# Context attention: stacked keys and queries loaded twice by one transfer each, second batch's keys moved ahead of the query stores

## The chip, the cores and the metric

The kernel runs on one core of one Trainium2 chip. The metric is the device time of one execution in microseconds (us). The engines are named as in the profile: PE (matmul) with PEld (its weight load), DVE (vector), ACT (scalar), POOL (GpSimd) and SP (the queue that issues most DMAs).

## The reference, cut

Two layers of a gated transformer block run over eight batches of 100 tokens with 256 features; the context has 361 rows a batch. The change lies in the cross attention of the second layer, with 16 heads of 16 features.

```python
def _L1_xattn_ref(x1, x2, wq, wk, wv, wo, bo):      # x1: (8, 100, 256), x2: (8, 361, 256)
    q = (x1 @ wq.T).reshape(b, n, HEADS, HEAD_DIM).transpose(0, 2, 1, 3)
    k = (x2 @ wk.T).reshape(b, m, HEADS, HEAD_DIM).transpose(0, 2, 1, 3)
    v = (x2 @ wv.T).reshape(b, m, HEADS, HEAD_DIM).transpose(0, 2, 1, 3)
    dots = jnp.einsum('bhnd,bhmd->bhnm', q, k) * SCALE
    attn = jax.nn.softmax(dots, axis=-1)
    out = jnp.einsum('bhnm,bhmd->bhnd', attn, v)
    out = out.transpose(0, 2, 1, 3).reshape(b, n, DIM)
    return out @ wo.T + bo

x = x + tanh(g_xattn[0]) * _L0_xattn_ref(layernorm(x), ctx, ctx, mask, ...)   # one head
x = x + tanh(g_ffn[0])   * _L0_ffn_ref(layernorm(x), ...)                     # 16 experts, top 1
x = x + tanh(g_xattn[1]) * _L1_xattn_ref(layernorm(x), ctx, ...)              # the stage of the change
x = x + tanh(g_ffn[1])   * _L1_ffn_ref(layernorm(x), ...)                     # self attention, 8 experts
```

## The kernel before

Each engine has a program of its own, written out by hand, and semaphores order them. Everything stands in `build`; the SP program is the function under `@block.sync` (L413), the POOL program the one under `@block.gpsimd` (L621). PE's instructions are recorded through a helper, so that most matmuls have line L1553.

**The stacks.** In the context attention the scores of a head are one matmul. Its weights are `q4`, its moving operand `k4`, both with 128 partitions. Keys and queries are each held as a high and a low part (`kx[:, b, 0]` and `kx[:, b, 1]`, likewise `qx`), and a matmul over 128 partitions sums the products of the parts. For that the partitions of `k4[b % 2]` hold, for even and odd heads (index `odd`), both parts (`l`) of the 16 features, and all of that twice (index `r`): 2 x 2 x 2 x 16 = 128 rows. A row of `k4` is 8 heads by `CEV` = 362 columns; a load takes half of it, 4 heads, 5,792 bytes. `q4[:, b % 2]` likewise holds each part of the queries twice, with zeros in the rows of the other parity; a row is 8 heads by 100 tokens, 3,200 bytes. Both stacks have two buffers, by `b % 2`.

**How they are filled.** ACT and DVE write the parts to `kx` and `qx`. POOL stores a batch's keys to `kx_dram` (`store_k`, L701 to L705, two stores a batch, semaphores `c_kst0` and `c_kst1`), SP stores the first four batches' queries to `qx_dram` (`store_first_q`, L545 to L551, semaphore `c_qst0`). SP then loads them back in the layout of the stacks: `load_k(b, part)` (L520 to L530) with four loads of 32 partitions, `load_q(b)` (L532 to L541) with eight loads of 16 partitions. The copies are loads of their own: for keys, `r` takes the same source rows to another place.

```python
for odd in range(2):
    for r in range(2):
        at = 64 * odd + 2 * DH * r
        sp.dma_start(k4[b % 2][at:at + 2 * DH, cut].bitcast(f32),
                     kx_dram[b, odd].rearrange("l (d h) c -> (l d) h c", d=DH)[:, cut])
```

**Waits.** `load_k(b, part)` waits for the stores of the batch's keys (L521) and, from batch 2 on, until the shifted scores (below) of half of batch b - 2 have been read from the buffer (`c_st`, L523). `load_q(b)` waits from batch 2 on for all of batch b - 2 (L534). SP issues in the order of the program: keys of batch 0; `store_first_q(0, 1)`, the queries of batch 0; a wait for these four stores (L556); `load_q(0)`; `store_first_q(1, 4)`; `load_k(1, 0)` and `load_k(1, 1)`; a wait for the stores (L561); `load_q(1)`; then for each later batch `load_k(b, 0)`, `load_q(b)`, `load_k(b, 1)` (L563 to L568), and weights of the last layer after batch 3 (L569 to L578).

**PE's order.** PE first computes keys, values and queries of the first batches, and then runs over 32 groups t of four heads (L1956 to L1972): for each it does `shifted_scores(t, j)` for three blocks of keys, and between them `scores` of the group two ahead. `scores(n)` waits for `c_k4` at the first head of each half batch (L1924) and for `c_q4` at the first head of a batch (L1926). PE executes in order: while `scores` waits, all behind it waits, the weighted values and the parts of other stages put between (`bank6_part`) too. After `scores(n)` the maximum of each head is taken on DVE (L1322), POOL turns it into a diagonal (L722), and ACT takes the exponential of the shifted scores (L989).

**Pieces of rows.** Loads of a number of rows that isn't a multiple of 16 are mostly issued in two pieces by `by16` (L63 to L65).

Of the kernel before, what the change touches and what calls it, by code (L numbers as in the profile page):

```python
# [17 lines left out]
NB, T, D = 8, 100, 256  # L18
# [5 lines left out]
CEV = CTX + 1  # L24
NT = NB * T
HALF = NT // 2
NH, DH = 16, 16
# [147 lines left out]
def build(nc, A, out):  # L175
    f32, f32r, i32, u8 = mybir.dt.float32, mybir.dt.float32r, mybir.dt.int32, mybir.dt.uint8
# [3 lines left out]
    with ctx:  # L180
# [3 lines left out]
        def sem(name):  # L184
            return ctx.enter_context(nc.semaphore(name))
# [163 lines left out]
        def part(start, *dims):  # L349
            names = "abcd"[:len(dims)]  # L350
            return split[:, start:start + int(np.prod(dims))].rearrange(
                f"p ({' '.join(names)}) -> p {' '.join(names)}", **dict(zip(names[:-1], dims[:-1])))

        NHP = NH // 2
        K4W, Q4W, KXW, QXW = NHP * CEV, 2 * NHP * 2 * T, 2 * KT * CEV, 2 * KT * NT
        k4 = [part(0, NHP, CEV), part(K4W + Q4W, NHP, CEV)]
        q4 = part(K4W, 2, 2, NHP * T).rearrange("p u o (h t) -> p u o h t", h=NHP)
# [11 lines left out]
        def s(name):  # L369
            if name not in S:  # L370
                S[name] = sem(name)
            return S[name]
# [34 lines left out]
        xs_dram, yt_dram, kx_dram, qx_dram = A["xs_dram"], A["yt_dram"], A["kx_dram"], A["qx_dram"]  # L407
# [6 lines left out]
        def _(sp):  # L414
# [105 lines left out]
            def load_k(b, part):  # L520
                sp.wait_ge(s(f"c_kst{b % 2}"), 32 * (b // 2 + 1))  # L521
                if b >= 2:
                    sp.wait_ge(s("c_st"), NJ * (NG * (b - 2) + NG // 2 * (part + 1)))  # L523
                cut = slice(NHP // 2 * part, NHP // 2 * (part + 1))
                for odd in range(2):
                    for r in range(2):
                        at = 64 * odd + 2 * DH * r
                        sp.dma_start(k4[b % 2][at:at + 2 * DH, cut].bitcast(f32),
                                     kx_dram[b, odd].rearrange("l (d h) c -> (l d) h c", d=DH)[:, cut]) \
                            .then_inc(s(f"c_k4_{b % 2}{part}"), 16)  # L530

            def load_q(b):  # L532
                if b >= 2:
                    sp.wait_ge(s("c_st"), NJ * NG * (b - 1))  # L534
                for odd in range(2):
                    for hl in range(2):
                        for copy in range(2):
                            at = 64 * odd + 2 * DH * hl + DH * copy
                            sp.dma_start(q4[at:at + DH, b % 2, odd].rearrange("p h t -> p (h t)").bitcast(f32),
                                         qx_dram[b, odd, hl].rearrange("(d h) t -> d (h t)", d=DH)) \  # L540
                                .then_inc(s(f"c_q4_{b % 2}"), 16)  # L541

            for part in range(2):
                load_k(0, part)
            def store_first_q(a, z):  # L545
                for ready, hl in (("c_qh", 0), ("c_ql", 1)):
                    for odd in range(2):
                        sp.wait_ge(s(ready), odd + 1)
                        sp.dma_start(qx_dram[a:z, odd, hl].rearrange("b p t -> p b t"),
                                     qx[0][:, hl, odd, T * a:T * z].rearrange("p (b t) -> p b t", t=T).bitcast(f32)) \  # L550
                            .then_inc(s("c_qst0"), 16)  # L551


            store_first_q(0, 1)
            sp.wait_ge(s("filled"), FILL["queries"])
            sp.wait_ge(s("c_qst0"), 64)  # L556
            load_q(0)
            store_first_q(1, NB // 2)
            load_k(1, 0)
            load_k(1, 1)  # L560
            sp.wait_ge(s("c_qst0"), 128)  # L561
            load_q(1)
            for b in range(2, NB):  # L563
                load_k(b, 0)
                if b == NB // 2:
                    sp.wait_ge(s("c_qst1"), 64)
                load_q(b)
                load_k(b, 1)  # L568
                if b == 3:  # L569
                    sp.wait_ge(s("filled"), FILL["values"])  # L570
                    sp.dma_start(wq2, A["L1_ffn_Wq"].rearrange("(k p) n -> p k n", p=128)).then_inc(s("ld_wd"), 16)
                    sp.dma_start(wkvc[:, :, 0:DC], A["L1_ffn_Wk_c"].rearrange("(k p) n -> p k n", p=128)).then_inc(s("ld_wd"), 16)
                    sp.dma_start(wkvc[:, :, DC:], A["L1_ffn_Wv_c"].rearrange("(k p) n -> p k n", p=128)).then_inc(s("ld_wd"), 16)
                    sp.dma_start(wkv2[0:DC, 0], A["L1_ffn_Wk"]).then_inc(s("ld_wd"), 16)
                    sp.dma_start(wkv2[DC:, 1], A["L1_ffn_Wv"]).then_inc(s("ld_wd"), 16)
                    sp.dma_start(wge[:, :, 0:2], A["L1_ffn_Wg_gate"].rearrange("(k p) n -> p k n", p=128)).then_inc(s("ld_wd"), 16)
                    sp.dma_start(wge[:, :, 2:], A["L1_ffn_We_gate"].rearrange("(k p) n -> p k n", p=128)).then_inc(s("ld_wd"), 16)
                    sp.dma_start(wdn[:], A["L1_ffn_W_shared_out"].rearrange("(k p) n -> p k n", p=128)).then_inc(s("ld_wd"), 16)  # L578
# [972 lines left out]
        def _(pe):  # L1551
            def mm(o, l, r, start, stop):
                return nc.tensor.matmul(o, l, r, start=start, stop=stop)  # L1553
# [65 lines left out]
            for i in range(NB + 4):  # L1619
                if 2 <= i < NB + 2:  # L1620
                    b = i - 2
# [11 lines left out]
                if i < NB:  # L1633
                    b = i
# [9 lines left out]
                if 2 <= i < NB + 2:  # L1644
                    b = i - 2
# [7 lines left out]
                if 3 <= i < NB + 3:  # L1653
                    b = i - 3
# [7 lines left out]
                if i >= 4:  # L1662
                    b = i - 4
# [74 lines left out]
            for i in range(NPAIR + 1):  # L1738
                if i < NPAIR:
# [6 lines left out]
                    for w in range(2):  # L1746
                        for k in range(KT):
                            for e in range(2):
                                at = (2 * k + w) * F
# [5 lines left out]
                if i >= 1:  # L1755
                    p = i - 1
# [124 lines left out]
            with pe.If(over > 0):  # L1881
                pe.wait_ge(s("b_ysb"), NPAIR)
                with pe.Fori(0, NE) as e:
                    pe.wait_ge(s("o_ld"), 32 * e + 32)
                    pe.wait_ge(s("o_col"), e + 1)
                    for b in range(NB):
                        pe.wait_ge(s("o_res"), NB * e + (b + 1))
                        for w in range(2):
                            for k in range(KT):
                                at = (2 * k + w) * F  # L1890
# [30 lines left out]
            def scores(n):  # L1921
                b, h = n // NH, n % NH
                if h % (NH // 2) == 0:
                    pe.wait_ge(s(f"c_k4_{b % 2}{2 * h // NH}"), 64 * (b // 2 + 1))  # L1924
                if h == 0:
                    pe.wait_ge(s(f"c_q4_{b % 2}"), 128 * (b // 2 + 1))  # L1926
                if n >= 3:
                    pe.wait_ge(s("c_max"), n - 2)
                mm(PB[SB[n % 3]][0:T, 0:CEV], q4[:, b % 2, h % 2, h // 2, :], k4[b % 2][:, h // 2, :],
                   True, True).then_inc(s("c_s"), 1)  # L1930
# [25 lines left out]
            for n in range(4 * AHEAD):  # L1956
                scores(n)
            for t in range(NQUAD):
                for j in range(NJ):
                    if j == NJ - 1:  # L1960
                        for w, b, i in bank6(t, "middle"):
                            bank6_part(w, b, i)
                    shifted_scores(t, j)
                    if t + AHEAD < NQUAD:
                        scores(4 * (t + AHEAD) + j)
                if t + AHEAD < NQUAD:
                    scores(4 * (t + AHEAD) + 3)
                if t >= 2 and t % 2 == 0:
                    weighted_values(t - 2)
                    weighted_values(t - 1)  # L1970
                for w, b, i in bank6(t, "end"):
                    bank6_part(w, b, i)  # L1972
            weighted_values(NQUAD - 2)
            weighted_values(NQUAD - 1)
            for n in range(4 * NB + 3):
                b, g = n // 4, n % 4
                if n < 4 * NB:
# [5 lines left out]
                    for q in range(4):  # L1983
                        h = 4 * g + q
# [80 lines left out]
            for g in range(NX // 2):  # L2065
# [5 lines left out]
                for k in range(KT):  # L2071
                    for q in range(2):
                        at = (2 * k + q) * ET
# [3 lines left out]
            for u in range(2 * FT, 4 * FT):  # L2077
                half, f = u // FT - 2, u % FT
# [79 lines left out]
```

## Time and profile before

| what | us |
|---|---|
| median of 3 runs | 539.88 (535.42 to 540.3) |
| the profiled execution, its own time | 537.77 |
| its span, first to last instruction | 535.8 |
| PE busy | 497.8 (93%) |
| DVE busy | 275.7 (51%) |
| ACT busy | 184.8 (34%) |
| POOL busy | 161.2 (30%) |
| mean granted clock of PE | 0.984 |

The span runs from the first to the last instruction; the execution's own time has 1.97 us more around it. Busy shares are averages over stages. The context attention lies at about 187 to 321 us of the span. In the profile `split` is the buffer that holds `k4`, `q4` and `kx`, `big_r` the one that holds `qx`.

### The profile page before, as it was taken

Reading aid. Unit: us, or ns where it says so; the run is one execution under the profiler, and the core shown is the slowest. Engines: PE = TensorE matmul, PEld = TensorE weight load, DVE = VectorE, ACT = ScalarE, POOL = GpSimd, SP = SyncE. Lnnn points to the kernel's source line nnn. Section 1 sums busy time; section 2 is a strip of 40 time slices with the busy share of each in tenths; the row PEclk is TensorE's granted clock in tenths of the full one; section 3 lists DMA queues with packets and bytes.
Section 4 is the critical chain, followed back from the end, with each engine's and each line's share of the span. In section 5 each row is a group of like instructions: output and inputs, shape, how many; then the busy total and the mean of one; then the engine's idle time right before and its main releaser. Section 6 shows DMA issues by size and latency. Waiting matters only on the chain.

```text
span 535.8 us, 9449 instructions
## 1 busy us (share of the span) xinstructions
PE 497.8 (93%) x3452; PEld 337.3 (63%) x3452; DVE 275.7 (51%) x664; ACT 184.8 (34%) x428; POOL 161.2 (30%) x180
## 2 busy tenths in 40 slices
PE   9989898999998958999999988899999899999991
PEld 8556654454556637888878777787866575444441
DVE  3367561212227554556576886988654226123352
ACT  1333231211114433555555554556662104100000
POOL 2230123011126042422342462543201477000242
PEclk9999999999999997999999999999999999999997
DMA  5999994499877694887555209300000154011100
GB/s 138 268 274 294 404 345 126 158 342 389 330 244 209 159 258 103 226 206 192 155 153 130 63 1 332 140 2 4 1 1 1 41 162 118 26 34 57 27 11 24
DMA packets 52588, 82.33 MB, mean 154 GB/s; under 512 B 10910, under 2 KB 41126, under 8 KB 52541
## 3 DMA queue, kind: packets, MB, share of 16 engines
q1 hardware_dynamic: 45788, 69.05, 43.5%
q0 software_dynamic: 5776, 12.13, 7.2%
q10 hardware_dynamic: 976, 0.53, 0.5%
q8 instruction: 29, 0.48, 0.4%
q14 instruction: 19, 0.15, 0.1%
HBM read 66.87 MB, written 15.15 MB: 153 GB/s over the span
## 4 chain that ended last, share of the span: by engine, by line
PE 74%; DVE 13%; issue 5%; DMA 2%; ACT 2%; POOL 2%; POOLq 0%; SPq 0%; DVEq 0%; ACTq 0%
PE pb L1553 69%; DVE nmx L1322 2%; DVE nmx L1414 1%; DVE hN L1113 1%; POOL xs_dram L657 1%; DVE prob L1417 1%; PE pb L1994 1%; DMA hN<-yt_dram 1%; PE pb L1761 1%; DVE ctxbuf L1344 1%; PE pb L1563 1%; DVE x L1265 1%; PE pb L1725 1%; DMA xs_dram<-arena,slot 1%; PE pb L1851 1%
## 5 line engine op out<-in xcount | busy, mean ns | idle before, releaser
L1553 PE MATMUL pb<-split 128*100 128x362 f32 (+2 forms) x320 | 77.2, 326 | 10.2 <-issue 7.1
L1322 DVE TENSOR_REDUCE nmx<-pb 100x1 f32<-100x361 f32 x128 | 62.3, 525 | 34.7 <-PE pb L1553 34.4
L1553 PE MATMUL pb<-ring,big 128*116 (+1 forms) x232 | 76.8, 578 | 0.0
L1553 PEld LDWEIGHTS pb<-split 128*100 128x100 f32 (+2 forms) x320 | 55.6, 181 | 19.8 <-issue 9.8
L989 ACT ACTIVATE big<-pb 121x400 f32<-121x400 f32 (+1 forms) x96 | 48.1, 504 | 28.5 <-PE pb L1553 25.9
L1553 PEld LDWEIGHTS pb<-ring,big 128*116 128x116 f32 (+1 forms) x232 | 31.2, 162 | 42.0 <-issue 40.9
L722 POOL TENSOR_TENSOR shift<-consts,nmx 100x400 fp32r<-100x400 f32 x32 | 28.2, 882 | 82.6 <-DVE nmx L1322 76.4
L1553 PE MATMUL pb<-big,arena 121*32 121x100 f32 (+3 forms) x1072 | 45.1, 265 | 1.7 <-ACT arena L836 1.2
L1553 PEld LDWEIGHTS pb<-big,arena 121*32 121x32 f32 (+3 forms) x1072 | 29.8, 114 | 14.6 <-issue 3.6
L1553 PE MATMUL pb<-shift 100*121 100x400 f32 (+1 forms) x96 | 35.0, 365 | 0.2 <-POOL shift L722 0.2
L1553 PE MATMUL pb<-hT,wgu 128*128 128x400 f32 (+1 forms) x100 | 33.0, 469 | 1.3 <-DVE big L1207 1.0
L637 POOL TENSOR_TENSOR rstd<-std,minus_half 100x4 f32<-100x4 f32 (+2 forms) x12 | 11.4, 948 | 70.7 <-DVE std L1108 44.8
L1553 PE MATMUL pb<-wdn,big 128*100 128x256 f32 x128 | 29.2, 380 | 1.3 <-DVE big L1431 1.3
L1553 PE MATMUL pb<-ctxbuf 128*100 128x100 f32 x256 | 28.0, 253 | 0.0
L1553 PEld LDWEIGHTS pb<-ctxbuf 128*100 128x100 f32 x256 | 26.1, 168 | 1.4 <-issue 0.8
L691 POOL TENSOR_TENSOR ctxbuf<-tT,consts 128x1600 f32<-128x1600 f32 x8 | 24.4, 3045 | 7.4 <-PE pb L1553 7.4
L1553 PE MATMUL pb<-big,ring 128*128 128x464 f32 x64 | 25.3, 554 | 0.2 <-DVE big L1522 0.2
L1553 PEld LDWEIGHTS pb<-wdn,big 128*100 128x100 f32 x128 | 20.8, 167 | 7.4 <-DVE big L1431 2.0
L669 POOL DMA_INDIRECT yt_dram<-arena,tok x8 | 7.8, 978 | 56.4 <-ACT arena L889 49.2
L1553 PEld LDWEIGHTS pb<-hT,wgu 128*128 128x128 f32 x100 | 17.7, 190 | 10.9 <-DVE big L1207 1.1
L1032 ACT ACTIVATE prob<-prob 100x400 f32<-100x400 f32 x32 | 17.2, 537 | 19.4 <-DVE prob L1417 19.3
L1553 PE MATMUL pb<-wc,ctxbuf 128*121 128x256 f32 x96 | 23.7, 383 | 0.0
(277 smaller groups left out, 836.1 us busy)
## 6 DMA issues: line engine op xcount, KB each, us to landing
ring<-in_L_ffn_gate_up_proj SPq DMA_DIRECT2D x12, 1024.0 KB, 9.5
split<-kx_dram SPq DMA_DIRECT2D x64, 181.0 KB, 3.9
ring<-in_L_ffn_down_proj SPq DMA_DIRECT2D x12, 512.0 KB, 6.9
kx_dram<-split POOLq DMA_DIRECT2D x16, 362.0 KB, 4.9
ctxbuf<-in_L_ffn_gate_up_proj SPq DMA_DIRECT2D x4, 1024.0 KB, 9.1
ring<-in_L_ffn_W_experts SPq DMA_DIRECT2D x4, 1024.0 KB, 12.4
ctxbuf<-in_ctxT SPq DMA_DIRECT2D x10, 361.0 KB
split<-qx_dram SPq DMA_DIRECT2D x64, 50.0 KB, 2.1
```

The costliest lines, as they stand in the source:

```text
L637: nc.gpsimd.tensor_tensor(to[:, a:z], var[:, a:z], minus_half[0:var.shape[0], a:z], ALU.pow) \
L657: nc.gpsimd.indirect_dma_start(xs_dram, bass.IndirectOffsetOnAxis(slot[:, b:b + 1], 0), xs[:, b, :], None, bounds_check=NSLOT - 1, oob_is_ ...
L669: nc.gpsimd.indirect_dma_start(yt_dram, bass.IndirectOffsetOnAxis(tok[:, i:i + 1], 0), yb[:, i % 2, :], None, bounds_check=NT - 1, oob_is_ ...
L691: nc.gpsimd.tensor_tensor(qbd[:, b % 2].rearrange("p k (h t) -> p k h t", h=8), q, m, ALU.mult) \
L722: nc.gpsimd.tensor_tensor(diag[:, t % 2].rearrange("t (h q) -> t h q", h=4), ident[0:T, 0:T].unsqueeze(1).to_broadcast([T, 4, T]), nmx[:, ...
L989: nc.scalar.activation(pTq[0:KEYS_OF[j], t % QUADS, j, :], PB[ST[j]][0:KEYS_OF[j], 0:4 * T], ACT.Exp) \
L1032: nc.scalar.activation(prob4[:, n % 3, :], prob4[:, n % 3, :], ACT.Exp).then_inc(s("d_p"), 1)
L1113: nc.vector.tensor_scalar(hN[:, b, :], x[:, b, :], mv[:, b, 0:1], rstd[:, b:b + 1], ALU.subtract, ALU.mult).then_inc(s("n_hN"), 1)
L1265: nc.vector.scalar_tensor_tensor(out=x[:, b, :], in0=hN[:, b, :], scalar=tg[0:T, 2:3], in1=x[:, b, :], op0=ALU.mult, op1=ALU.add).then_inc ...
L1322: nc.vector.tensor_reduce(nmx[:, t % 4, q:q + 1], PB[SB[n % 3]][0:T, 0:CTX], AX.X, ALU.max, negate=True) \
L1344: link(nc.vector.tensor_tensor(w4, w4, sin, ALU.mult))
L1553: return nc.tensor.matmul(o, l, r, start=start, stop=stop)
```

## The change

Both copies of a stack's rows come from one load, whose source is the block of rows with a broadcast dimension of size 2 and step 0 put in front. For that the order of the partitions in the stacks changes (copy, then parity, for the keys; part, then parity, for the queries). A half batch of keys is one load of 128 partitions instead of four of 32, a batch's queries are four loads of 32 partitions instead of eight of 16. PE's waits count 16 instead of 64, and 64 instead of 128. The loads of batch 1's keys move in SP's program from behind `store_first_q(1, 4)` to ahead of `store_first_q(0, 1)`.

```diff
--- before.py
+++ after.py
@@ -522,23 +522,19 @@
                 if b >= 2:
                     sp.wait_ge(s("c_st"), NJ * (NG * (b - 2) + NG // 2 * (part + 1)))
                 cut = slice(NHP // 2 * part, NHP // 2 * (part + 1))
-                for odd in range(2):
-                    for r in range(2):
-                        at = 64 * odd + 2 * DH * r
-                        sp.dma_start(k4[b % 2][at:at + 2 * DH, cut].bitcast(f32),
-                                     kx_dram[b, odd].rearrange("l (d h) c -> (l d) h c", d=DH)[:, cut]) \
-                            .then_inc(s(f"c_k4_{b % 2}{part}"), 16)
+                rows = kx_dram[b].rearrange("o l (d h) c -> (o l d) (h c)", d=DH)[:, CEV * cut.start:CEV * cut.stop]
+                sp.dma_start(k4[b % 2][:, cut].rearrange("p h c -> p (h c)").bitcast(f32),
+                             rows.unsqueeze(0).to_broadcast([2, 4 * DH, CEV * NHP // 2])).then_inc(s(f"c_k4_{b % 2}{part}"), 16)
 
             def load_q(b):
                 if b >= 2:
                     sp.wait_ge(s("c_st"), NJ * NG * (b - 1))
                 for odd in range(2):
                     for hl in range(2):
-                        for copy in range(2):
-                            at = 64 * odd + 2 * DH * hl + DH * copy
-                            sp.dma_start(q4[at:at + DH, b % 2, odd].rearrange("p h t -> p (h t)").bitcast(f32),
-                                         qx_dram[b, odd, hl].rearrange("(d h) t -> d (h t)", d=DH)) \
-                                .then_inc(s(f"c_q4_{b % 2}"), 16)
+                        at = 64 * hl + 2 * DH * odd
+                        rows = qx_dram[b, odd, hl].rearrange("(d h) t -> d (h t)", d=DH)
+                        sp.dma_start(q4[at:at + 2 * DH, b % 2, odd].rearrange("p h t -> p (h t)").bitcast(f32),
+                                     rows.unsqueeze(0).to_broadcast([2, DH, NHP * T])).then_inc(s(f"c_q4_{b % 2}"), 16)
 
             for part in range(2):
                 load_k(0, part)
@@ -551,13 +547,13 @@
                             .then_inc(s("c_qst0"), 16)
 
 
+            load_k(1, 0)
+            load_k(1, 1)
             store_first_q(0, 1)
             sp.wait_ge(s("filled"), FILL["queries"])
             sp.wait_ge(s("c_qst0"), 64)
             load_q(0)
             store_first_q(1, NB // 2)
-            load_k(1, 0)
-            load_k(1, 1)
             sp.wait_ge(s("c_qst0"), 128)
             load_q(1)
             for b in range(2, NB):
@@ -1921,9 +1917,9 @@
             def scores(n):
                 b, h = n // NH, n % NH
                 if h % (NH // 2) == 0:
-                    pe.wait_ge(s(f"c_k4_{b % 2}{2 * h // NH}"), 64 * (b // 2 + 1))
+                    pe.wait_ge(s(f"c_k4_{b % 2}{2 * h // NH}"), 16 * (b // 2 + 1))
                 if h == 0:
-                    pe.wait_ge(s(f"c_q4_{b % 2}"), 128 * (b // 2 + 1))
+                    pe.wait_ge(s(f"c_q4_{b % 2}"), 64 * (b // 2 + 1))
                 if n >= 3:
                     pe.wait_ge(s("c_max"), n - 2)
                 mm(PB[SB[n % 3]][0:T, 0:CEV], q4[:, b % 2, h % 2, h // 2, :], k4[b % 2][:, h // 2, :],
```

## Rows read from the trace of the kernel before

**Rows 1.** The page: span, busy time of the engines, DMA in 40 slices.

```profile
span 535.8 us, 9449 instructions
PE 497.8 (93%) x3452; PEld 337.3 (63%) x3452; DVE 275.7 (51%) x664; ACT 184.8 (34%) x428; POOL 161.2 (30%) x180
...
DMA  5999994499877694887555209300000154011100
```

**Rows 2.** The chain in order of time: start us, us, what.

```profile
186.93 0.46 issue
...
195.27 7.05 issue
202.32 15.70 PE pb L1553 x157
...
240.05 11.59 PE pb L1553 x107
...
256.86 11.59 PE pb L1553 x107
```

**Rows 3.** Timeline, DMA issues of POOL and SP: start us, us, what.

```profile
165.51 2.96 POOL L704 DMA_DIRECT2D kx_dram<-split  x4
170.76 4.22 SPq L528 DMA_DIRECT2D split<-kx_dram  x8
175.57 2.64 SPq L549 DMA_DIRECT2D qx_dram<-big_r  x4
181.02 3.56 SPq L539 DMA_DIRECT2D split<-qx_dram  x8
184.62 2.09 SPq L549 DMA_DIRECT2D qx_dram<-big_r  x4
186.75 3.76 SPq L528 DMA_DIRECT2D split<-kx_dram  x8
191.17 4.18 SPq L539 DMA_DIRECT2D split<-qx_dram  x8
```

**Rows 4.** Windows: PE, PEld, DVE, ACT, POOL busy; then clock, DMA share, GB/s.

```profile
203.00:206.00 3.00, 3.00 (x29) 2.46 (x32) 1.99 (x4) 1.01 (x2) 0.00 (x0) 0.50 0.98 238
208.00:209.00 1.00, 1.00 (x7) 0.94 (x7) 0.24 (x1) 0.49 (x1) 0.00 (x0) 0.73 0.00 0
```

**Rows 5.** DMA issues: what, queue, count, KB each, us to landing.

```profile
split<-kx_dram SPq DMA_DIRECT2D x64, 181.0 KB, 3.9
kx_dram<-split POOLq DMA_DIRECT2D x16, 362.0 KB, 4.9
split<-qx_dram SPq DMA_DIRECT2D x64, 50.0 KB, 2.1
qx_dram<-big_r SPq DMA_DIRECT2D x4, 150.0 KB, 3.7
qx_dram<-big_r SPq DMA_DIRECT2D x4, 50.0 KB, 3.2
```

**Rows 6.** Windows as in rows 4, in stretches of steady transfers.

```profile
172.00:176.00 4.00, 3.92 (x18) 2.58 (x17) 3.68 (x15) 1.90 (x4) 1.01 (x1) 1.00 0.94 229
53.00:66.00 13.00, 10.62 (x67) 7.83 (x66) 7.76 (x31) 3.49 (x9) 1.42 (x2) 1.00 1.04 407
150.00:152.00 2.00, 2.00 (x13) 1.27 (x13) 0.96 (x3) 0.00 (x0) 0.00 (x0) 1.00 1.03 365
```

**Rows 7.** Timeline of SP, as in rows 3: stores of 100 rows each.

```profile
42.87 4.47 SPq L455 DMA_DIRECT2D yt_dram<-zero_rows  x8
```

**Rows 8.** Windows as in rows 4, during stores of 128 and of 100 rows.

```profile
41.00:42.00 1.00, 1.00 (x5) 0.65 (x4) 0.50 (x2) 0.00 (x0) 0.00 (x0) 1.00 1.06 397
46.00:47.00 1.00, 1.00 (x8) 0.78 (x7) 0.93 (x3) 0.00 (x0) 0.00 (x0) 1.00 0.90 140
```

**Rows 9.** Timeline of PE: the scores of the last half batch begin.

```profile
307.86 0.55 PE L1553 MATMUL pb<-split 128*121 128x200 f32 x2
308.44 0.53 PE L1553 MATMUL pb<-split 128*100 128x362 f32 x3
```

## The prediction

> **What bounds the kernel now.** I read the page first. PE is busy for 93% of the span, and the sixteen DMA engines are near full in the slices before half of the span and empty in many behind it [rows 1]: a change of loads can cost little only where PE is busy and transfers have room. The chain in order of time comes next. From 202 us to the end of the context attention it is almost wholly PE, and it repeats from batch to batch: 256.86 - 240.05 = 16.8 us for a batch of 16 heads [rows 2]. So in the steady part PE sets the pace and the loads are hidden. The one hole is at 195.27 us, 7.05 us in which the chain shows only an issue wait [rows 2]. SP's timeline names it: the keys of batch 1 were issued at 186.75, its queries only from 191.17 to 195.35 [rows 3], and PE's next instruction is the first score of batch 1. After the hole PE is granted the lower of its two clock levels: 0.50 (1.2 GHz) in 203 to 206 us, 0.73 on average in 208 to 209, so full again from about 208.5 [rows 4]. Some 6 us at half clock cost 3 us more. The start is tight too: PE's first score follows a 0.46 us issue wait at 186.93 and so starts at 187.39 [rows 2], and the queries of batch 0 were issued from 181.02 to 184.58 [rows 3] and take 2.1 us to land [rows 5], at 186.7.
>
> **The change part by part.**
>
> *Issues.* A batch has 16 loads now (8 of keys, 8 of queries) and 6 after. SP takes 4.22 us for eight of them [rows 3], some 0.5 us each, so 10 x 0.5 = 5 us of SP a batch go, 40 us in all. They lie beside PE's 16.8 us a batch and are worth nothing by themselves, except in the hole at 195 us. PE's waits are as many as before and only count otherwise; that costs nothing.
>
> *Bytes.* They stay the same. A key load now has 181 KB, 32 rows of 5,792 bytes; four are 741 kB, the new load's 128 rows. Eight query loads of 50 KB [rows 5] are 410 kB, four loads after. A batch moves 2 x 741 + 410 = 1,892 kB.
>
> *How many DMA engines carry a new load.* This decides the case. Every key or query load of before has its rows outermost (32 or 16 of them). The new source has the two copies outermost, then 64 (or 16) rows. If a load is dealt out along its outermost dimension, there are two shares: one copy on one engine, the other on a second, each for 64 rows of 5,792 bytes. No load of before has such a dimension, so no row prices it. The bounds are sixteen engines and two. The nearest rows: eight stores of 100 rows, issued in 4.47 us [rows 7], ran at 140 GB/s in 46 to 47 us, stores of 128 rows of about the same length at 397 GB/s shortly before [rows 8]. The number of rows outermost thus seems to matter, although 819 kB in 4.47 us, 183 GB/s of issue, would explain part of it. I take two, because the pattern must be cut along some dimension and its first has become two.
>
> The Trainium skill states this outright (DMA: Bandwidth & Descriptors, section Why a DMA increments its semaphore by 16 and not by 1, and Rules for kernel authors): the number of engines is the largest up to 16 that divides the slowest dimension of both sides, and a leading broadcast of c copies confines the DMA to at most c engines; on this queue they are the lowest-numbered ones. By it every key and query load runs on the same two engines, and the sum below holds; without it the first rival does. No row here shows it yet.
>
> *The rate of one engine.* GB/s over 16 times the share gives it. The key loads of before: 229 / (16 x 0.94) = 15.2 in 172 to 176 us; the big weight loads: 407 / (16 x 1.04) = 24.5; context rows of 1,444 bytes beside weights: 365 / (16 x 1.03) = 22.1 [rows 6]. I take 24.5: the two latter fill all 128 partitions as the new loads do, while a key load of before has all its rows in 32 partitions; and of the two, the longer rows lie nearer to 5,792 bytes. At 24.5 GB/s a new key load takes 741 / 2 / 24.5 = 15.1 us, four query loads 410 / 2 / 24.5 = 8.4 us, a batch 38.6 us where PE needs 16.8. The stage becomes bound by two engines.
>
> *The move.* `load_k(1)` goes ahead of the query stores. SP waits there for `c_kst1`; POOL issues the four stores of both batches' keys until 168.47 [rows 3] and they take 4.9 us [rows 5], so this wait ends near 173.4 and holds up only query stores that were issued from 175.57 on [rows 3]. It goes past every wait of the first `load_q` too. But its two transfers are now queued ahead of the query stores, whose shares on the two engines come last.
>
> *The sum, against the profiled execution.* First key load at 170.8 [rows 3]. Four key loads: 60.5, to 231.3. Behind them the stores of batch 0's queries land 3.2 later [rows 5]: 234.5. `load_q(0)`: 8.4 and 2.1 to land: first scores at 245.0 instead of 187.4. Stores of the next queries 3.7 [rows 5], `load_q(1)` 8.4 + 2.1: 259.2. PE is done with the half of batch 0 that frees the buffer by then, so the six batches 2 to 7 follow without a gap: 6 x 38.6 = 231.6, to 490.8. Other traffic has a sixteenth of its bytes on each of the two: key stores of batches 2 to 7, 12 x 362 KB [rows 5], 11 us; the weights of L571 to L578 and the later queries, by their shapes 1.9 MB, 5 us. With 2.1 to land, the last half batch arrives at 509. From its first score to the end PE has 535.8 - 308.4 = 227.4 us [rows 9], unchanged, and about 3 us for the lower clock after waiting [rows 4]: span 739.4, and 1.97 us around it make 741. The hole at 195 us is gone in this, swallowed by larger ones: PE waits some 22 us in each batch. The profiled execution stands 2.1 us (0.4%) under the median of the runs, 539.88.
>
> **The rivals.** *All sixteen engines carry the new loads* (faster). Then the move does what it says: batch 1's keys are in at 190, `load_q(1)` is issued by about 188 in four issues instead of eight, and the hole goes, 7 us, with the 3 us of slow clock. Against it: both batches' keys, 2.96 MB at the 229 GB/s of [rows 6], take 13 us from 170.8, to 184, so the query stores land some 3 us later; two us come back from four fewer issues. 537.8 - 10 + 1 = 529. It decides from the point where a batch's transfers fit into PE's 16.8 us: 1,892 kB / (16.8 us x 24.5 GB/s) = 4.6, so from five engines on. For it speaks that the loads of before have room in the stage; against it the new outermost dimension.
>
> *Two engines at the rate of today's key loads*, 15.2 GB/s (far slower): a key load takes 24.4 us, a batch's queries 13.5, a batch 62.3. First scores at 287, batch 1's queries at 307, six batches 374, other traffic 26: 708, and 227 + 3 + 2: 941. For it speaks that these are the same rows from the same place; against it that 22.1 to 24.5 is seen wherever 128 partitions are filled. At 22.1 the sum is 777.
>
> *Something between*, four engines: 19.3 us a batch, 2.5 us a batch lost and 23 us at the start, less the 10 of the hole: about 570.
>
> *No change to speak of*: sixteen engines, but the early keys delay batch 0's queries by as much as the hole is worth, the 10 us. The chain would then show the first score near 197 us.
>
> **How the numbers follow.** Two engines at 22 GB/s or more: 0.69, and the forecast, 741, is its sum. Two engines slower than that: 0.14. Four engines or so: 0.03. Sixteen with gain: 0.11. Nothing: 0.03. A measurement of this kernel tells a change of about 1% from none. Slower by over 1% is 0.69 + 0.14 + 0.03 = 0.86, the same 0.03, faster 0.11. The range must leave out the 0.11 and 0.06 at the low end, where the other cases lie far away; it reaches from 695 (28.6 GB/s, 17% over the 24.5) up to 900 (16.5 GB/s), which leaves out the corner of the second rival. All of it lies on the slower side.
>
> **What would show it.** Right: in the stage the DMA share is near 2/16 = 0.12 at about 50 GB/s, against 0.94 and 229 GB/s in 172 to 176 us now; a key load takes 15 us or more from issue to landing; PE's first score is near 245 us; PE waits about 22 us a batch, with the lower clock after each wait; from the last half batch on the trace looks as before, 227 us long. A DMA share of 0.5 and more with key loads of 4 to 6 us would mean the first rival. A first score near 190 us with holes of PE later on would mean that the queue order costs nothing and only the pace. What makes the prediction wrong above all is the number of engines; after it the rate of one engine with long rows, which moves the sum by 36 us from 24.5 to 22.1.

## The result and the profile after

| | before | after |
|---|---|---|
| median of four runs each, us | 539.12 | 722.51 (719.41 to 726.58) |
| the profiled execution, us | 537.77 | 726.58 |
| its span, us | 535.8 | 724.8 |
| PE busy, us | 497.8 | 534.9 |
| mean granted clock of PE | 0.984 | 0.864 |

The changed kernel is slower by a third: the ratio is 1.3424 with a 95% interval of [1.3364, 1.3484]. This is the top of the page after, to be read beside [rows 1]:

```profile
span 724.8 us, 9369 instructions
PE 534.9 (74%) x3452; PEld 362.5 (50%) x3452; DVE 278.4 (38%) x664; ACT 185.8 (26%) x428; POOL 161.5 (22%) x180
...
PE   9898999998700364746656554647999999999993
...
PEclk9899999999955577777768786968999999999998
DMA  6999748984111232213121211110800000430201
GB/s 166 242 253 379 257 149 313 396 286 141 53 53 62 63 122 92 89 65 126 53 90 53 89 53 54 54 54 14 316 34 3 1 1 25 128 103 15 60 11 26
```

From the eleventh slice to the twenty-seventh the DMA share is between 1 and 3 tenths, and the rate falls again and again to 53 GB/s, as to a floor. PE has work for half of that time, and its clock goes between the two levels. The instruction count fell by 80, the issues taken away.

SP's DMA issues after (start us, us, what), for [rows 3]:

```profile
175.92 28.13 SPq L526 DMA_DIRECT2D split<-kx_dram  x4
204.10 17.43 SPq L545 DMA_DIRECT2D qx_dram<-big_r  x4
236.79 2.71 SPq L536 DMA_DIRECT2D split<-qx_dram  x4
```

Four issues of key loads now take SP 28.13 us, where eight took 4.22 [rows 3]. The query stores behind them are issued only from 204.10 on, land so that the loads of batch 0's queries go out at 236.79, and PE's first score starts at 247.72. All begins 5.2 us later than in the profile of before: the stages ahead, which are the same, took that much longer. One other execution below starts as late, the one with the move undone (176.42), and all the others start within 1 us of 170.76. No run shows why.

Windows of the stage after, columns as in [rows 4], the first to be read beside the 229 GB/s at a share of 0.94 of [rows 6]:

```profile
182.00:200.00 18.00, 12.27 (x50) 8.25 (x48) 6.51 (x11) 7.03 (x14) 0.00 (x0) 0.97 0.13 53
380.00:420.00 40.00, 21.96 (x178) 17.29 (x178) 11.45 (x28) 9.35 (x21) 6.13 (x8) 0.79 0.17 69
420.00:430.00 10.00, 7.39 (x74) 6.49 (x75) 4.93 (x10) 2.61 (x6) 0.95 (x1) 0.66 0.13 53
```

While only key and query loads run, the share is 0.13 and the rate 53 GB/s: 2/16 of the engines, each at 53 / 2 = 26.5 GB/s. The starts of PE's scores, with the idle time before each in brackets, show what that makes of the batches:

```profile
247.72 4.04 PE L1549 MATMUL pb<-split 128*100 128x362 f32 x10 [53.45 <-DMA split<-qx_dram]
...
263.90 0.96 PE L1549 MATMUL pb<-split 128*100 128x362 f32 x3 [6.99 <-issue]
...
369.09 0.96 PE L1549 MATMUL pb<-split 128*100 128x362 f32 x3 [13.73 <-issue]
...
384.90 0.99 PE L1549 MATMUL pb<-split 128*100 128x362 f32 x3 [5.22 <-DMA split<-kx_dram]
...
406.72 0.96 PE L1549 MATMUL pb<-split 128*100 128x362 f32 x3 [10.41 <-issue]
```

From batch 2 on PE stops twice a batch: some 10 to 14 us for the first half of the keys with the queries, some 5 us for the second half. A batch takes 406.72 - 369.09 = 37.6 us, against 16.8 [rows 2]. The chain shows the last half batch, whose scores start at 495.14:

```profile
465.12 29.98 DMA split<-kx_dram
495.14 7.82 PE pb L1549 x74
```

Of the 189 us by which the span grew, 181.5 lie between the first key load and these scores: 319.2 us after, against 308.44 [rows 9] - 170.76 [rows 3] = 137.7 before.

### The profile page after: what moved, and what is told of

It is laid out like the page before. It is cut to its first block, busy times and chain, and to the rows that moved or that the text cites. A ratio compares the mean times of both kernels' runs of the same rounds, so it can differ in the third digit from the quotient of the medians.

```text
span 724.8 us, 9369 instructions
## 1 busy us (share of the span) xinstructions
PE 534.9 (74%) x3452; PEld 362.5 (50%) x3452; DVE 278.4 (38%) x664; ACT 185.8 (26%) x428; POOL 161.5 (22%) x180
## 4 chain that ended last, share of the span: by engine, by line
PE 42%; DMA 24%; SPq 17%; DVE 6%; issue 6%; POOL 3%; ACT 1%; ACTq 0%; POOLq 0%; DVEq 0%
PE pb L1549 39%; DMA split<-kx_dram 15%; SPq L536 5%; SPq L526 4%; SPq L545 2%; DMA qx_dram<-big_r 2%; DMA kx_dram<-split 2%; SPq L567 2%; DMA consts<-in_consts 1%; DMA split<-qx_dram 1%; DMA arena<-in_L_xattn_Wk 1%; SPq L428 1%; DVE nmx L1410 1%; POOL xs_dram L653 1%; DVE prob L1413 1%
## 5 line engine op out<-in xcount | busy, mean ns | idle before, releaser
L1549 PE MATMUL pb<-split 128*100 128x362 f32 (+2 forms) x320 | 92.2, 382 | 160.0 <-issue 77.0
L1549 PEld LDWEIGHTS pb<-split 128*100 128x100 f32 (+2 forms) x320 | 66.2, 219 | 174.8 <-issue 138.2
L1318 DVE TENSOR_REDUCE nmx<-pb 100x1 f32<-100x361 f32 x128 | 64.4, 530 | 203.0 <-PE pb L1549 198.8
L1549 PE MATMUL pb<-big,arena 121*32 121x100 f32 (+3 forms) x1072 | 48.9, 283 | 1.8 <-ACT arena L832 1.6
L1549 PEld LDWEIGHTS pb<-big,arena 121*32 121x32 f32 (+3 forms) x1072 | 33.7, 125 | 16.6 <-issue 3.3
L1549 PE MATMUL pb<-shift 100*121 100x400 f32 (+1 forms) x96 | 40.0, 417 | 0.0
L1549 PE MATMUL pb<-hT,wgu 128*128 128x400 f32 (+1 forms) x100 | 35.8, 500 | 1.3 <-DVE big L1203 1.0
L1549 PE MATMUL pb<-ctxbuf,wc 128*128 128x362 f32 x64 | 30.2, 619 | 0.0
L700 POOL DMA_DIRECT2D kx_dram<-split x16 | 11.8, 745 | 63.8 <-DVE split L1323 63.8
L1549 PE MATMUL pb<-hT,ring 128*128 128x400 f32 x64 | 24.5, 534 | 0.3 <-ACT hT L1037 0.3
```

The source lines that it names most:

```text
L700: nc.gpsimd.dma_start(kx_dram[b, :, hl].rearrange("o p c -> p o c"), kx[:, b % 2, hl].bitcast(f32)) \
L1318: nc.vector.tensor_reduce(nmx[:, t % 4, q:q + 1], PB[SB[n % 3]][0:T, 0:CTX], AX.X, ALU.max, negate=True) \
```

## The experiments

The theory under test: a load is dealt out along its outermost dimension, so that the broadcast of two put in front leaves it two engines, always the same two. The rivals: that reading rows twice in one load, or long loads over all partitions, is slow by itself; and that the order of the queue costs the time.

**Copies inside, rows outside.** The changed kernel with the broadcast of the key loads as the inner dimension; a query load takes the high and the low part of a copy, rows outside. The partitions follow, so that the copies of a key row stand side by side.

```diff
-                             rows.unsqueeze(0).to_broadcast([2, 4 * DH, CEV * NHP // 2])).then_inc(s(f"c_k4_{b % 2}{part}"), 16)
+                             rows.unsqueeze(1).to_broadcast([4 * DH, 2, CEV * NHP // 2])).then_inc(s(f"c_k4_{b % 2}{part}"), 16)
...
-                    for hl in range(2):
-                        at = 64 * hl + 2 * DH * odd
-                        rows = qx_dram[b, odd, hl].rearrange("(d h) t -> d (h t)", d=DH)
+                    for copy in range(2):
+                        at = 64 * odd + 2 * DH * copy
                         sp.dma_start(q4[at:at + 2 * DH, b % 2, odd].rearrange("p h t -> p (h t)").bitcast(f32),
-                                     rows.unsqueeze(0).to_broadcast([2, DH, NHP * T])).then_inc(s(f"c_q4_{b % 2}"), 16)
+                                     qx_dram[b, odd].rearrange("l (d h) t -> d l (h t)", d=DH)).then_inc(s(f"c_q4_{b % 2}"), 16)
```

> The changed kernel with the copies as the inner dimension: a key load's source is 64 rows outermost, then the two copies; a query load's source is 16 rows outermost, then the high and low part. As many loads, bytes and rows as in the change, in its order. Theory (a load is dealt out along its outermost dimension, which was 2): all sixteen engines carry the loads, the DMA share in the stage rises from 0.13 to 0.7 or more, the hole at 195 us is gone, and the time is 525 to 532, below the kernel before. Rival (reading every row twice in one load, or long loads over 128 partitions, is slow by itself): the stage stays bound by loads and the time stays above 680.

Measured: 531.22 us (12 runs), ratio to the kernel before 0.9931 [0.9892, 0.9971]. With the same number of loads, of the same bytes, and every key row still read twice by one load, 191 us come back. A window while both batches' keys load, and PE's scores of batch 0 and batch 1:

```profile
170.00:176.00 6.00, 5.23 (x24) 3.60 (x25) 5.68 (x20) 3.23 (x7) 1.01 (x1) 1.00 0.86 251
```

```profile
187.09 0.71 PE L1548 MATMUL pb<-split 128*100 128x362 f32 x3 [1.47 <-DMA split<-qx_dram]
...
195.83 0.58 PE L1548 MATMUL pb<-split 128*100 128x362 f32 x3 [0.86 <-issue]
```

The share is 0.86, and the hole before batch 1 is 0.86 us instead of 7.05 [rows 2]. Reading twice and long loads aren't slow by themselves.

**No broadcast, two outermost.** The kernel before; only the 32 rows of a key load come in another order, so that they no longer run together, and the queries' rows are placed to match.

```diff
-                for odd in range(2):
-                    for r in range(2):
-                        at = 64 * odd + 2 * DH * r
...
-                                     kx_dram[b, odd].rearrange("l (d h) c -> (l d) h c", d=DH)[:, cut]) \
+                for r in range(2):
+                    for l in range(2):
+                        at = 64 * r + 2 * DH * l
+                        rows = kx_dram[b, :, l].rearrange("o (d h) c -> o d (h c)", d=DH)[:, :, CEV * cut.start:CEV * cut.stop]
```

> The kernel before, in its order and with as many loads of as many rows and bytes, but the 32 rows of a key load come in the order parity, feature (2 outermost, then 16) instead of one run of 32 rows; no broadcast, no row read twice by one load; queries as before with their partitions reordered to match. Theory (2 outermost means two engines): keys alone take 1.48 MB / (2 x 26.5 GB/s) = 28 us a batch where PE has 17, so 620 to 670. Rival (the broadcast, or reading a row twice in one load, is the cause): 535 to 545.

Measured: 670.73 us in a single run, 0.7 us over the upper end of what was expected. With no broadcast at all, the key loads fall to the same floor:

```profile
395.00:405.00 10.00, 8.62 (x78) 7.12 (x79) 3.10 (x6) 3.15 (x7) 0.85 (x1) 0.64 0.13 53
```

That is the sharpest test: the number of loads, of rows and bytes in each, of the partitions it fills (32) and the order in the program are those of the kernel before; only which rows a load takes, and in what order, is new.

**A series: 16, 8, 4 and 2 outermost.** The kernel before with key loads of 16 rows, as the query loads have, and the 16 rows of every load split into L outermost and 16 / L inside. For L = 2:

```diff
+                            rows = kx_dram[b, odd, l].rearrange("(u v h) c -> v u (h c)", u=DH // 2, v=2)
...
-                                         qx_dram[b, odd, hl].rearrange("(d h) t -> d (h t)", d=DH)) \
+                                         qx_dram[b, odd, hl].rearrange("(u v h) t -> v u (h t)", u=DH // 2, v=2)) \
```

> The control of a series: the kernel before with every key load cut into two of 16 rows (16 key and 8 query loads a batch, 24 issues instead of 16), the 16 rows in one run, so 16 outermost. Bytes and order as before. Theory: sixteen engines, 11 to 12 us of issues a batch hidden beside PE's 17, a little later at the start: 540 to 560. Rival (the number of issues or the 16-row form is itself slow): above 580, and then the series is read against this.

> As spread_16, but the 16 rows of each load come in the order 8 outermost, 2 inside (the same 16 rows, placed on other partitions, for keys and queries alike). Theory (engines = outermost count): eight engines, 1,892 kB / (8 x 26.5 GB/s) = 8.9 us a batch, hidden: within 15 us of spread_16. Rival (only a broadcast or a dimension of 2 hurts): equal to spread_16.

> As spread_16, with 4 outermost and 4 inside. Theory: four engines, 1,892 / (4 x 26.5) = 17.8 us a batch, just over PE's 16.8, and with both batches' first keys 14 us each at the start: 20 to 60 us over spread_16, 565 to 610. Rival (any split of the run of 16 rows is slow): as slow as spread_2. Rival (only a dimension of 2 hurts): equal to spread_16.

> As spread_16, with 2 outermost and 8 inside; no broadcast, no row read twice by one load. Theory: two engines, 35.7 us a batch as in the change: 710 to 735, the time of the changed kernel, with a DMA share near 0.13. Rival (the broadcast makes the change slow): near spread_16.

| outermost | us | ratio to the kernel before |
|---|---|---|
| 16 | 542.46 | 1.0129 [1.0081, 1.0176] |
| 8 | 558.17 | 1.0403 [1.0270, 1.0536] |
| 4 | 579.95 | 1.0809 [1.0703, 1.0916] |
| 2 | 717.08 | 1.3365 [1.3236, 1.3495] |

The same window of each while the first keys load, for L = 16, 8, 4 and 2 (share and GB/s stand last):

```profile
174.00:182.00 8.00, 8.00 (x34) 5.34 (x33) 3.38 (x10) 3.67 (x9) 1.01 (x1) 1.00 0.99 172
```

```profile
174.00:182.00 8.00, 8.00 (x32) 5.53 (x33) 5.16 (x17) 3.15 (x8) 1.01 (x1) 0.79 0.43 132
```

```profile
174.00:182.00 8.00, 8.00 (x37) 5.60 (x36) 4.63 (x16) 4.05 (x10) 1.01 (x1) 1.00 0.25 103
```

```profile
174.00:182.00 8.00, 8.00 (x34) 5.37 (x33) 3.14 (x8) 3.63 (x9) 0.44 (x1) 1.00 0.13 54
```

Shares of 0.25 and 0.13 are 4/16 and 2/16; 0.43 stays under 8/16. With two outermost and no broadcast the kernel is as slow as the changed one, within 1%. The time does not jump between 4 and 8, though: eight engines, which the theory had hidden entirely, still cost 15.7 us over sixteen, just outside what was expected.

SP's timeline shows where these 15.7 us come from. First two lines of the control, then three with 8 outermost and PE's wait behind them:

```profile
171.32 7.47 SPq L530 DMA_DIRECT2D split<-kx_dram  x16
...
183.16 3.56 SPq L540 DMA_DIRECT2D split<-qx_dram  x8
```

```profile
170.90 11.23 SPq L530 DMA_DIRECT2D split<-kx_dram  x16
...
252.27 5.64 SPq L530 DMA_DIRECT2D split<-kx_dram  x8
258.01 5.51 SPq L540 DMA_DIRECT2D split<-qx_dram  x8
```

```profile
265.34 0.96 PE L1554 MATMUL pb<-split 128*100 128x362 f32 x3 [3.80 <-issue]
```

An issue takes SP 0.70 us with 8 outermost, 0.47 in the control. The 24 loads of a batch so take it 11.2 + 5.5 = 16.7 us, as long as PE's 16.8, where the control has 11.0. A load of 16 x 5,792 bytes every 0.70 us is 132 GB/s, the rate of the window. So with eight outermost SP's issuing sets the pace, and the case doesn't show what eight engines can carry. PE's first score comes 4.7 us later than in the control (193.19 against 188.53), and at batch 4, whose queries are issued until 263.5, PE waits again.

**Queries alone, keys alone.** The changed kernel with only one of the two kinds of loads by broadcast, the other as before.

> The changed kernel with only the queries by broadcast loads; keys by four loads of 32 partitions as before, in the order of the change. Theory: queries alone are 410 kB / (2 x 26.5 GB/s) = 7.7 us a batch on two engines, less than PE's 17, so only the start and batch 1 are late: 535 to 550, with no waits for loads from batch 3 on. Rival (any broadcast load drags the other loads, since two engines fall behind for all of them): above 580.

> The changed kernel with only the keys by broadcast loads; queries by eight loads of 16 partitions as before, in the order of the change. Theory: keys are 28 us a batch on two engines, against 36 with the queries: the last keys land some 7.7 x 7 = 54 us earlier than in the change: 660 to 680. Rival (the key loads are slow whatever goes beside them, so queries don't matter): 715 to 728.

Measured: queries alone 590.85 us, ratio 1.1029 [1.0892, 1.1166], far above what the theory gave and in the range of its rival; keys alone 674.86 us, 1.2597 [1.2439, 1.2754], as the theory gave. The miss is the better teacher. SP's issues and PE's scores, queries alone:

```profile
221.94 2.52 SPq L539 DMA_DIRECT2D split<-qx_dram  x4
224.56 7.13 SPq L528 DMA_DIRECT2D split<-kx_dram  x8
```

```profile
236.84 0.96 PE L1552 MATMUL pb<-split 128*100 128x362 f32 x3 [5.76 <-issue]
...
258.43 0.96 PE L1552 MATMUL pb<-split 128*100 128x362 f32 x3 [3.40 <-issue]
```

Batch 2's queries go out at 221.94, once PE has left the buffer, which is half a batch (8.4 us) ahead of their use. PE resumes at 236.84, 14.9 us after the issue. So PE waits 2 to 7 us at every batch from batch 1 on, and after all but the last of these waits it starts at the lower clock (0.50 in 236 to 238 us), though the queries alone need only 410 / 53 = 7.7 us of two engines. It doesn't wait at the second half of a batch's keys, so the mechanism of the rival, that the other loads are dragged along, isn't what the trace shows. SP's next eight key loads and POOL's stores run in the same stretch:

```profile
226.00:228.00 2.00, 2.00 (x33) 1.70 (x22) 0.54 (x2) 0.75 (x3) 1.37 (x2) 1.00 0.88 256
228.00:230.00 2.00, 2.00 (x14) 1.76 (x13) 1.07 (x2) 1.41 (x4) 0.96 (x2) 1.00 0.97 294
...
232.00:234.00 2.00, 0.00 (x0) 0.00 (x0) 0.00 (x0) 0.00 (x0) 0.03 (x1) 0.74 0.97 229
```

All sixteen engines are at work there, at 256 / (16 x 0.88) = 18, 19 and 15 GB/s each instead of 26.5. At 17 GB/s an engine's 205 kB of queries take 12 us, and with 2 to land 14: an estimate that comes near the 14.9. No run takes the other loads away to show it.

**The order alone.** The kernel before with only the move, and the changed kernel with the move undone.

```diff
+            load_k(1, 0)
+            load_k(1, 1)
             store_first_q(0, 1)
...
             store_first_q(1, NB // 2)
-            load_k(1, 0)
-            load_k(1, 1)
```

> The kernel before with only the move: the keys of batch 1 are loaded ahead of the query stores, by the old loads. Theory: the hole of 7 us before batch 1 closes and with it the 3 us of slow clock, while the first scores come 1 to 5 us later, because 2.96 MB now go ahead of the query stores: 529 to 535. Rival (the move is what costs, by holding up the query stores): above 550.

> The changed kernel with the move undone: broadcast loads as in the change, but batch 1's keys behind the query stores as before. Theory (the bytes on two engines set the time, in whatever order): the first scores come about 28 us earlier, near 215 to 220 us, but batch 1's queries are queued behind its keys and everything from there on is where it was: 715 to 728. Rival (a part of the loss is the query stores standing behind 60 us of keys): 28 us or more come back, below 700.

Measured: the move alone 537.46 us, ratio 1.0021 [0.9989, 1.0054], no difference and no gain, against the expectation; the change without it 721.62 us, the time of the change. The chain of the move alone:

```profile
179.25 7.69 DMA qx_dram<-big_r
...
190.15 2.02 DMA split<-qx_dram
...
192.31 0.61 PE pb L1553
...
201.29 1.25 issue
202.54 12.88 PE pb L1553 x157
```

The hole is down to 1.25 us, but the first score starts at 192.31 instead of 187.39, and batch 1 starts at 202.54, where it was at 202.32 [rows 2]. The 16 key loads held the query stores up by as much as they saved. On two engines it comes to the same. With the move undone PE's scores of batch 0 and batch 1 start so:

```profile
220.00 4.04 PE L1549 MATMUL pb<-split 128*100 128x362 f32 x10 [27.41 <-DMA split<-qx_dram]
...
262.45 0.96 PE L1549 MATMUL pb<-split 128*100 128x362 f32 x3 [34.00 <-issue]
```

The first score comes 43.6 us after the first key load (176.42) instead of 71.8, but batch 1's first at 262.45, against 263.90.

**Fewer loads, without the move.** Copies inside, in the order of the kernel before.

> As rows_outer, but with the loads of batch 1's keys back behind the query stores, as in the kernel before: fewer loads alone, on sixteen engines. Theory: half of the issues ahead of batch 1's queries are gone, so that they are issued about 3 us earlier and the hole shrinks from 7 to some 3 us: 530 to 536, between rows_outer and the kernel before. Rival (issues are worth nothing): 538.

Measured: 528.75 us, ratio 0.9885 [0.9826, 0.9945], the lowest median here and a little better than expected. It can't be told from the version with the move (531.22). Batch 1's scores in the chain:

```profile
196.17 13.12 PE pb L1548 x158
```

The hole is closed without any move: batch 1 starts at 196.17, 6 us before 202.32 [rows 2].

## Why the prediction was right

*Two engines.* Right, and shown: the share is 0.13, putting the rows outside undoes the loss, and two outermost without a broadcast makes it again. The rule of the Trainium skill (DMA: Bandwidth & Descriptors, Rules for kernel authors), that an outermost dimension of size c confines a load to at most c engines, agrees with the shares at 2 and 4; at 8 the share stays below the bound. The rows that the prediction took as a hint don't bear it out, though: the stores of 100 rows ran at 140 GB/s with a share of 0.90 [rows 8], so nearly all engines were at work, only slowly.

*The rate of an engine.* 24.5 GB/s was taken, 26.5 measured, and the second rival's 941 us is out. The reason given for the choice, that the new loads fill all 128 partitions, wasn't it: the loads of 32 and of 16 partitions with two outermost ran at 53 and 54 GB/s too, 26.5 and 27 an engine. The 15.2 of the key loads of before belongs to sixteen engines at once. That part was luck.

*The sum.* From the first key load to the first score: 74.2 predicted, 71.8 measured (247.72 - 175.92). Batch 1's first score: 88.4 predicted, 88.0 measured. Two errors cancel here: at 26.5 GB/s the terms of the sum give 68.9 and 82.4, and the query stores and loads took longer than their landing times of before. From batch 1's first score to that of the last half batch, at 495.14: 249.8 predicted, 231.2 measured. The 18.6 us are the rate: six batches of 1,892 kB at 53 GB/s are 214.2, other traffic 16 x 24.5 / 26.5 = 14.8, landing 2.1, together 231.1. The tail: 230.4 predicted, 724.8 - 495.14 = 229.7 measured. With these differences and the 5.2 us of the unchanged stages 741 becomes 727, for the 726.6 of the profiled execution; the median, 722.5, is 2.5% below the forecast.

*The wait of PE.* 22 us a batch were predicted. In 380 to 420 us PE is idle for 18.0 of 40, so 17 a batch: at a mean granted clock of 0.79 PE's own 16.8 us take 20.6. That costs nothing here, being hidden behind the loads.

*The move.* Counted as part of the queue, it did what the sum says. That it matters neither way on two engines follows from the sum only when read to its end: the 55 us by which the first score comes later (247.72 - 187.39, less the 5.2) and the later batches are one queue of bytes, and undoing the move shifts bytes within it.

*The first rival* was near in its time (529 against 531.22), but its gain of 9 us was twice the 4.5 measured (535.73 for the kernel before in the same runs), and a step of it was wrong: it gave the closed hole to the move. The move closes the hole and loses the same at the start; what goes with the small hole in both orders is that fewer loads stand ahead of batch 1's queries. The case "no change to speak of" has the mechanism of the move alone, at half its size: the first score came 4.9 us later, at 192.31, not 10 us later near 197.

*The point from which it decides*, 4.6 engines, is a step of the first rival that the runs don't bear out. It compares a batch's bytes with PE's 16.8 us. But a load is also issued late, when its buffer is free, half a batch before its use for the queries, and it must land within that beside all other loads. By throughput, queries alone on two engines should have been free; they cost 55 us. All loads with eight outermost cost 16 us, but there SP's issues took as long as PE's batch, so where the point lies stays open.

## What to carry to other kernels

Merging loads saves issues, but look at which dimension ends up outermost in the merged pattern: a copy dimension of two in front put 1.9 MB a batch on two engines. Put the rows outside and the copies inside, and let the partition order follow. And price a transfer that waits for its buffer by the time from issue to landing against the slack it has, not only by bytes against the pace of the stage. Where many small loads are issued, add up the issuing engine's time as well.

## What was not expected of the hardware

While the two engines had loads waiting, SP itself stood still: an issue of a key load took up to 13.7 us, and the query stores behind it weren't issued, although the share was 0.13. The first weight of the last layer was held in the same way, 11.47 us in one issue against 0.59 with the rows outside. That a queue was full is the likely reason; no run shows how much it holds. The line of the key loads after (issue duration in ns, min/median/max), and that of the weight:

```profile
L526 SPq DMA_DIRECT2D split<-kx_dram x16: 495/3538/13702, 175.9 to 465.1; - x16
```

```profile
312.23 11.47 SPq L567 DMA_DIRECT2D wgu<-in_L_ffn_Wq  x1
```

And the rate of an engine fell with the number at work: in the series, with 16 partitions a load, 2 outermost gave 54 / 2 = 27 GB/s an engine, 4 gave 103 / 4 = 26, 8 gave 132 / (16 x 0.43) = 19 for a busy one and 16 gave 172 / (16 x 0.99) = 11. The loads over 128 partitions with rows outside moved 251 at a share of 0.86, 18 each. The series doesn't tell whether the partitions or the memory behind set this.
